# One loop over all expert tiles from tile 4 on, each step under its condition

## The diff under test

`SURE`, which was (26 - 2) / 2 = 12, is gone, and with it the loop without conditions. All iterations from tile 4 on run in the loop whose steps ask `used > t`. Its bounds are now 2 and 17, where the first loop had 2 and 12 and the second 12 and 17. `used` is read from SBUF before the loop, as before. This holds for all five engines, since all call `tiles`; TensorE has two such steps in each tile.

```diff
-        SURE = (LEAST - 2) // 2
 
         def tiles(eng, body, ready=None):
...
             used = eng.value_load(used_i[0:1, 0:1], min_val=LEAST, max_val=TILES)
-            with eng.Fori(2, SURE) as q:
-                for s in range(2):
-                    body(2 * q + s, s, q, sure)
-            with eng.Fori(SURE, TILES // 2 + 1) as q:
+            with eng.Fori(EARLY // 2, TILES // 2 + 1) as q:
                 for s in range(2):
                     body(2 * q + s, s, q, if_used)
```

## The computation

```python
x = x + adj @ (layernorm(x) * gnn_W)          # x: 3327 x 256, adj: 3327 x 3327
y = layernorm(x)
gate_scores = y @ Wg + bg                     # 8 experts
topk_scores, topk_idx = top_k(gate_scores, 2)
topk_weights = softmax(topk_scores)
h = relu(y @ W1[e] + b1[e])                   # for each expert e: 256 -> 1024
expert_outputs = h @ W2[e] + b2[e]            # 1024 -> 256
x = x + sum(take(expert_outputs, topk_idx) * topk_weights)
```

## Where the time went without the edit

| what | value |
|---|---|
| median of 3 runs | 663.4 us (663.09 to 664.82) |
| the profiled execution, its time / its span | 666.35 us / 664.6 us |
| TensorE matmul busy | 626.5 us (94%) |
| TensorE's share of the chain that ended last | 86% |
| VectorE, ScalarE, GpSimd busy | 67%, 46%, 43% |
| TensorE busy in 450 to 480, 510 to 540, 600 to 630 us | 29.76, 29.73, 29.08 us of 30 |
| longest idle time of TensorE from 385 us on | 2.85 us before 397.41 us, put down to "issue" |

### Profiler output for the unedited kernel

One profiled execution on the slowest core, in us unless ns is written; L12 is line 12 of the kernel. 1 busy time (PEld: TensorE's weight loads), 2 busy tenths in 40 slices (PEclk: granted clock), 3 DMA queues, 4 the chain that ended last, 5 costly groups with the idle time before them and its releaser, 6 DMA issues.

```text
span 664.6 us, 18781 instructions
## 1 busy us (share of the span) xinstructions
PE 626.5 (94%) x5314; PEld 519.6 (78%) x5315; DVE 444.9 (67%) x1262; ACT 308.6 (46%) x562; POOL 289.0 (43%) x301
## 2 busy tenths in 40 slices
PE   1699999999999999999997989999999999999994
PEld 1588999999999999999985757776777777677772
DVE  5756566576665765757778776776776767786771
ACT  3757677676776743343341333333342333333331
POOL 3665655655556523122133434344443344344343
PEclk9899999999999999999997999999999999999998
DMA  8579778887877746456236545353443354344332
GB/s 284 164 262 337 258 269 305 272 291 241 294 277 266 279 170 224 172 178 203 72 69 154 110 66 71 53 77 60 65 74 62 57 79 69 58 75 73 56 55 32
DMA packets 84205, 103.54 MB, mean 156 GB/s; under 512 B 46093, under 2 KB 76363, under 8 KB 80843
## 3 DMA queue, kind: packets, MB, share of 16 engines
q1 hardware_dynamic: 71962, 85.78, 41.9%
q0 software_dynamic: 12064, 17.18, 14.4%
q10 hardware_dynamic: 144, 0.13, 0.1%
HBM read 74.36 MB, written 22.71 MB: 146 GB/s over the span
## 4 chain that ended last, share of the span: by engine, by line
PE 86%; DVE 4%; DMA 4%; issue 2%; ACT 2%; POOL 1%; SPq 0%; DVEq 0%; POOLq 0%
PE acc L1081 30%; PE tp L1185 23%; PE acc L1200 14%; PE tp L1066 10%; PE acc L1202 7%; DMA adj_in<-in_adj_dram 2%; PE small L1102 1%; DMA w2s<-in_x_dram 1%; DVE wst L835 1%; PE small L1093 1%; DVE hid L989 1%; ACT w2s L473 1%; DMA out_dram<-adj_in,zi 1%; DVE adj_in L982 1%; POOL x_rows L625 0%
## 5 line engine op out<-in xcount | busy, mean ns | idle before, releaser
L1081 PE MATMUL acc<-hid,adjT 128*128 128x256 f16 x2028 | 248.9, 274 | 0.0
L1081 PEld LDWEIGHTS acc<-hid,adjT 128*128 128x128 f16 x2028 | 197.8, 99 | 22.0
L870 DVE SCALAR_TENSOR_TENSOR adjT<-tp,adjT 128x640 f16<-128x640 f32 (+1 forms) x156 | 114.3, 733 | 78.1 <-ACT adjT L494 74.2
L1185 PE MATMUL tp<-adj_in,w1s 128*128 128x256 f16 (+1 forms) x1488 | 163.7, 267 | 2.5 <-issue 2.5
L1185 PEld LDWEIGHTS tp<-adj_in,w1s 128*128 x1488 | 139.3, 98 | 26.1 <-issue 4.3
L1200 PE MATMUL acc<-w2s,hid 128*128 x456 | 149.9, 379 | 4.0 <-issue 4.0
L695 POOL DMA_INDIRECT out_dram<-adj_in,zi x62 | 98.0, 1580 | 97.9 <-ACT adj_in L559 79.1
L494 ACT ACTIVATE adjT<-tp 128x640 f16<-128x640 f32 (+1 forms) x156 | 98.2, 630 | 79.7 <-PE tp L1066 79.1
L1202 PE MATMUL acc<-w2s,hid 128*128 x456 | 124.3, 273 | 0.0
L1066 PE MATMUL tp<-ident,adj_in 128*128 128x128 f32 x676 | 101.4, 277 | 20.0 <-DMA adj_in<-in_adj_dram 11.5
L545 ACT ACTIVATE hid<-adj_in 128x512 f16<-128x512 f32 x124 | 76.1, 628 | 82.5 <-DVE adj_in L982 81.0
(11 more groups left out here) (140 smaller groups left out, 421.9 us busy)
## 6 DMA issues: line engine op xcount, KB each, us to landing
adj_in<-in_adj_dram SPq DMA_DIRECT2D x24, 1663.5 KB, 9.0
wst<-in_L_ffn_W_dram SPq DMA_DIRECT2D x32, 512.0 KB, 4.3
adj_in<-in_L_ffn_b_dram SPq DMA_DIRECT2D x31, 128.0 KB, 3.5
out_dram<-xin SPq DMA_DIRECT2D x26, 128.0 KB, 3.0
xin<-in_x_dram SPq DMA_DIRECT2D x25, 128.0 KB, 2.3
x_rows<-x_rows SPq DMA_DIRECT2D x8, 260.0 KB
x_rows<-w1s POOLq DMA_DIRECT2D x7, 260.0 KB, 5.4
adj_in<-in_adj_dram SPq DMA_DIRECT2D x1, 1455.6 KB, 8.8
```

What stands on the lines that cost most here:

```text
L870: nc.vector.scalar_tensor_tensor(adjT[:, g % NBUF, 1, 0:nb * P], tp[g % 2][:, 0:nb * P], S_ADJ, adjT[:, g % NBUF, 0, 0:nb * P], ALU.mult, ...
L1081: last = nc.tensor.matmul(acc[s][:, 0, :], adjT[:, g % NBUF, av, b * P:(b + 1) * P], hid[:, blk, hv, :], start=(blk == 0 and n == 0), stop ...
L1185: last = nc.tensor.matmul(h_ps[c // 2][:, c % 2, slots], w, xT[:, s, xv, k, slots], start=(k == 0 and n == 0), stop=(k == KD - 1 and n == 2))
```

## Forecast, written ahead of the run

TensorE was taken to bound the kernel where the change acts. Half tiles (2.9 us) and iteration ends (1.2 us) gave 4.1 us at most, cut to 2.4: 663.4 + 2.4 = 665.8 us, range 662.4 to 668.4 us.

## Timing with the edit

Slower: a run takes 0.59% more time than it did.

The changed kernel takes 669.03 us (median of 15 runs, 665.62 to 669.86), the kernel before beside it 664.62 us (15 runs, 663.09 to 665.0). The ratio is 1.0059, 95% interval 1.0047 to 1.0071: slower by 0.6%, 3.1 to 4.7 us.

A forecast was written before the change was run, and what follows sets the result against it.

The forecast's parts named there:

- TensorE bounds the stage: First loop: TensorE is busy 29.76 of 30 us, so conditions cost time only where its instruction stream falls behind its matmuls.
- The cost can be read from the kernel before: Same tiles in both loops: conditions add 0.17 us per iteration end after full tiles, 0.27 and 0.71 us around a half tile.
- a first pass through fresh code: Second loop's rows: part may be paid once in either kernel, so 2.4 us is taken of 4.1 us at most.
- An iteration's end after full tiles: Tiles 4 to 23, now under conditions: seven more iteration ends at 0.17 us add 1.2 us.
- Taking out the second loop's entry: Near that entry two ups started 8.00 us apart where 7.84 would be usual; removing it gives back only 0.16 us.
- The rival: First loop's entry: new layout removes 2.85 us idle, conditions cost about 1 us, ending about 661.5 us; faster by over 0.3%: 0.10.

## Looking back

### Why the prediction missed: right way and place, size too small

The forecast was 665.8 us (662.4 to 668.4), slower; measured were 669.03 us against 664.62, ratio 1.0059 (1.0047 to 1.0071). The forecast started from 663.4 us, the median of three runs; fifteen gave 664.62. So 1.2 of the 3.2 us that it fell short lie in the starting value, and the rest in the loss: it asked for 2.4 us, and the runs showed 3.1 to 4.7.

**The main cause** is that TensorE now carries out compares and branches on the number of used tiles in tiles 4 to 23, and can't hide them around half tiles. An "up" is TensorE's first multiply of a tile (256 to 1024), a "down" its second (1024 to 256); a half tile has 128 rows in place of 256. From the seventh up of the expert stage to the last TensorE takes 241.67 us instead of 238.68. With the one loop on TensorE alone it was 241.68 us (ratio 1.0068); on the other four engines alone 238.66 us (0.9994). With the two loops kept apart but the compares forced into the first, it was 241.74 us (1.0046). So it is neither the merging nor the other engines.

- *TensorE bounds the stage, and conditions on the other engines vanish in idle time.* Right: 238.66 us with those alone.
- *The cost can be read from the kernel before, which had the same half tile once without and once with conditions.* Right. Around a half tile the ups started 10.44, 9.74 and 7.84 us apart in the loop without, 10.61, 10.01 and 8.55 us in the loop with conditions. After the change all four half tiles show the conditional pattern: 10.05, 10.00, 9.97 and 9.99 us for the middle distance, 8.53, 8.55, 8.51 and 8.55 us for the one behind it.
- *Part of that may be a first pass through fresh code, so over half of 4.1 us is taken, 2.4.* This is the step that failed. In those two distances there was no such part: the fourth half tile, 150 us into the loop, costs what the first does. The three half tiles cost 1.09, 1.07 and 0.83 us, 3.0 us in sum, where 0.98 each had been read and then cut.
- *An iteration's end after full tiles costs 0.17 us, seven times.* Wrong: between full tiles it costs nothing, 10.44 us in both kernels. That 0.17 us had been read ahead of a half up, and there it is now 0.09, a part of the half tile's price. The other 0.08 did belong to the entry of the second loop: the distance of 10.61 us there is 10.53 in the one loop, and 10.60 again where the two loops were kept apart with the compares in both. The sum without the discount would have been 4.1 us through this error; without either it was 2.9 us, and the stretch shows 2.99.
- *Taking out the second loop's entry gives back 0.16 us.* Borne out, though the forecast's sum didn't subtract it: the third half tile, beside that entry, cost 0.83 us and not 1.09 or 1.07.
- *The rival: the idle 2.85 us at the loop's entry goes away with the other layout.* It isn't tied to the layout. Two traces of the unchanged kernel show 2.85 and 1.48 us, the changed one 0.98 us there and 0.94 behind it, with 241.67 us following all the same. The two spans, 664.6 and 665.3 us, would have said that nearly nothing was lost: the changed kernel's trace had a short entry and a short clock dip, the first trace of before long ones. Against the second trace of before (662.3 us), which had them short too, the change costs 3.0 us.

Why a half tile exposes what a full one hides can be read from TensorE's register and branch instructions in the traces, by how long ahead of its first matmul the instruction stream enters an up. A tile's two conditions take the stream 0.24 us ahead of the up and 0.13 us ahead of the down. Between full tiles the lead was 0.61 to 0.65 us in an iteration's first step and 1.09 to 1.15 us in its second; in the changed kernel it is 0.37 to 0.41 and 0.75 to 0.81 us (the loop's first iteration aside, where it is 0.31). No up in the loops of any trace has less than 0.31 us, so between full tiles there was lead to lose, and the conditions were free. Behind a half down the lead was already down to 0.38 and 0.31 us without conditions; with them it is 0.31, and the rest shows as about 0.5 us of idle time. The half up before it uses up lead too: it has half the columns but takes 4.30 us in the loop, where the half up of tile 4, in straight code, took 3.34:

```profile
380.28 3.34 PE L1185 MATMUL tp<-adj_in,w1s 128*128 128x128 f16 x48
```

The Trainium skill gives TensorE an instruction queue of depth 64 (Advanced Engine Details and Errata, Engine Queue Depths); the trace agrees in so far as the stream does run ahead of the matmuls, and how deep the queue is no run here shows. The same page (Control Flow Timing) puts a compare-and-branch at about 108 ns. Two are added per tile, so over the two tiles that a half tile touches an estimate from that page is 0.4 us. Here the record of one is 73 ns at the median, but 0.13 us pass from its start to the next instruction, and half of them have a register instruction beside them. With these a tile's conditions take 0.37 us, and the three tiles that lie between the ups compared take 1.1 us (an estimate from the traces, 3 times 0.37); measured were 0.8 to 1.1 us, and the measurement decides.

Open: the timed difference, 3.1 to 4.7 us, lies a little above what the traces settle. From the fifth up to the sixth, ahead of the stretch from the seventh, another 0.18 us was lost (8.73 instead of 8.55), 3.2 us in all. The three kernels in which TensorE carries out the compares and has the reads parted were 4.4, 4.0 and 2.9 us slower than the kernel before beside them, which lies on both sides of 3.2. The run-to-run places ahead of the loop move single runs by up to 2.3 us, and nothing here shows whether the change moves their mean.

### What to carry to other kernels

A condition in a hardware loop is priced at the place where the bounding engine's instruction stream has the least lead over its work, not at the mean one: behind a full down, 5.2 us of work, it was free, behind a half down of 2.6 us it cost 0.7. When the old kernel already holds the new pattern somewhere, take its distances as they are; a discount for "first pass" needs a row that shows it. And look for the compares in the trace before reading an experiment: a condition that the build can prove isn't there, and its run says nothing of branches.

### What the runs showed of the hardware

- In the traces of this kernel a compare-and-branch of TensorE's stream takes 73 ns at the median and 216 at most, and the read of one number from SBUF into a register about 0.30 us (57 reads, 0.296 to 0.317 us). Two reads behind each other ran one after the other.
- One added register instruction ahead of a read took the stream 0.10 us and showed as 0.13 us (7.97 instead of 7.84 us) behind the next half down.
- The idle time at the first entry of the loop varies in one and the same program, 1.48 and 2.85 us. The Trainium skill says that a taken branch out of the prefetched instructions waits for a fetch (Runtime: NRT & Kernel Launch, Instruction fetch mechanics); the place, just behind the entry of new code, fits that, but no run here isolated it.
- A stretch of 6 us in which TensorE was busy for 3.4 to 3.5 us was followed by a clock dip to 0.50, whose start and length varied between runs: 12.11 or 12.99 us for the same work.
